# Keep-warm products on ones taken out of TensorE's program, apart from the first six, in an eight-layer kernel

### What is the reference?

```python
x = x + attn_a0(layernorm(x))      # a0: softmax attention, 16 heads of 16
x = x + ffn0(layernorm(x))         # f1: one 256x256 product, scaled, with bias
x = x + attn_b0(layernorm(x))      # b0: softmax attention, 4 heads of 64, with biases
x = x + ffn0(layernorm(x))         # f3
x = x + retention(layernorm(x))    # r1: decayed linear attention, ternary weights, two RMS norms
x = x + ffn1(layernorm(x))         # f5: silu(x W1) * (x W3), Hadamard transform, W2; 256 -> 1024 -> 256
x = x + attn_b1(layernorm(x))      # b1: differential attention across the heads of each token
x = x + ffn1(layernorm(x))         # f7
```

### What does the change do?

The numbers of keep-warm calls are set to zero everywhere but at the start of the program: 6 calls remain of 99. Nothing else differs; no wait, buffer or real product is touched.

```diff
-WARM = {"start": 6, "a0": 0, "x": 1, "a0_turned": 3, "a0_tok": 0, "a0_att": 2, "a0_y": 0, "f1": 2, "b0": 7,
-        "b0_turned": 4, "f3": 1, "r1": 7, "r1_half": 0, "r1_first": 1, "r1_each": 0, "f5": 5, "b1": 5,
-        "b1_scores": 12, "b1_turned": 9, "b1_y": 21, "f7": 6}
+WARM = {"start": 6, "a0": 0, "x": 0, "a0_turned": 0, "a0_tok": 0, "a0_att": 0, "a0_y": 0, "f1": 0, "b0": 0,
+        "b0_turned": 0, "f3": 0, "r1": 0, "r1_half": 0, "r1_first": 0, "r1_each": 0, "f5": 0, "b1": 0,
+        "b1_scores": 0, "b1_turned": 0, "b1_y": 0, "f7": 0}
```

### What did one profiled run look like?

How to read it: one execution, slowest core, us unless ns; L and a number is a source line. 1 busy time by engine, 2 the same in 40 slices (tenths; PEclk the granted TensorE clock), 3 DMA queues, 4 the chain that set the end, 5 groups by cost and what they waited for, 6 DMA issues and landing times.

```text
span 214.3 us, 3363 instructions; the slowest of 8 cores (209.7 to 214.3 us)
## 1 busy us (share of the span) xinstructions
PE 184.0 (86%) x1332; PEld 152.3 (71%) x1332; DVE 123.9 (58%) x276; ACT 81.6 (38%) x179; POOL 50.1 (23%) x45
## 2 busy tenths in 40 slices
PE   7399799968778985958897999979994999999994
PEld 6288586636557763848666799858783778889993
DVE  0405675678879977897886253462199355054433
ACT  1193977930044720236133143501239314004431
POOL 4202699801352004692022000040000000020000
PEclk9979958999999999999999699999997556999999
DMA  4988999700000000000000000003750001300001
GB/s 129 289 176 289 118 370 332 200 10 0 0 0 0 3 0 0 0 0 3 0 3 2 0 3 0 0 3 99 148 52 0 0 3 17 81 0 3 0 0 49
DMA packets 20478, 12.76 MB, mean 60 GB/s; under 512 B 11824, under 2 KB 18864, under 8 KB 20464
## 3 DMA queue, kind: packets, MB, share of 16 engines
q1 hardware_dynamic: 16672, 11.04, 20.4%
q10 hardware_dynamic: 3792, 1.52, 3.0%
HBM read 11.25 MB, written 1.31 MB: 59 GB/s over the span
## 4 chain that ended last, share of the span: by engine, by line
PE 55%; DVE 24%; DMA 7%; ACT 7%; issue 4%; POOL 2%; ACTq 0%; POOLq 0%; DVEq 0%
PE SE L970 11%; PE SE L1003 5%; PE O L912 5%; PE O L979 4%; DMA ident<-in_ident 4%; PE XY L1042 4%; PE O L1062 3%; DVE xn L589 3%; DVE bn_parts L577 3%; DVE x L623 2%; ACT big L453 2%; PE SE L933 2%; PE SE L912 2%; PE XY L920 2%; POOL rstd L316 2%
## 5 line engine op out<-in xcount | busy, mean ns | idle before, releaser
L316 POOL TENSOR_TENSOR rstd<-spread_of,half_pow 128x1 f32<-128x1 f32 x16 | 9.5, 592 | 111.5 <-DVE spread_of L583 111.5
L912 PE MATMUL SE<-ones 128*128 128x256 f32 x122 | 33.0, 414 | 1.2 <-POOL ones L331 1.2
L912 PEld LDWEIGHTS SE<-ones 128*128 128x128 f32 x122 | 24.2, 207 | 4.3 <-POOL ones L331 1.2
L912 PE MATMUL O<-ones 128*128 128x256 f32 x74 | 19.0, 417 | 0.0
L920 PE MATMUL XY<-ident,xn 128*128 128x128 f32 x32 | 7.0, 314 | 12.9 <-DVE xn L589 9.5
L912 PEld LDWEIGHTS O<-ones 128*128 128x128 f32 x74 | 15.3, 211 | 3.0 <-issue 0.6
L920 PEld LDWEIGHTS XY<-ident,xn 128*128 128x128 f32 x32 | 3.7, 150 | 17.4 <-DVE xn L589 13.1
L979 PE MATMUL O<-w_high,hid_parts 128*128 128x256 f32 x64 | 13.9, 284 | 0.8 <-DVE hid_parts L667 0.8
L665 DVE TENSOR_TENSOR heads_out<-SE,heads_out 128x256 f32<-128x256 f32 x16 | 6.8, 425 | 12.6 <-ACT heads_out L430 12.3
L970 PE MATMUL SE<-xT_high,w_high 128*128 128x256 f32 x64 | 13.6, 296 | 0.1
L970 PE MATMUL SE<-xT_low,w_high 128*128 128x256 f32 x64 | 13.3, 290 | 0.0
(11 more groups left out here) (226 smaller groups left out, 398.1 us busy)
## 6 DMA issues: line engine op xcount, KB each, us to landing
w_low_raw<-in_w SPq DMA_DIRECT2D x2, 1024.0 KB, 10.8
w_a<-in_w SPq DMA_DIRECT2D x1, 1024.0 KB, 11.8
w_a_q<-in_a_q SPq DMA_DIRECT2D x1, 512.0 KB, 7.7
w_a_k<-in_a_k ACTq DMA_DIRECT2D x1, 512.0 KB, 9.8
ternary_q_raw<-in_r_q SPq DMA_DIRECT2D x1, 512.0 KB, 9.0
ternary_k_raw<-in_r_k SPq DMA_DIRECT2D x1, 512.0 KB, 9.5
ternary_o_raw<-in_r_o SPq DMA_DIRECT2D x1, 512.0 KB, 7.4
x<-in_hidden SPq DMA_DIRECT2D x1, 256.0 KB, 6.4
```

The costliest lines, as they stand in the source:

```text
L316: pool.tensor_tensor(rstd[:, t:t + 1], spread_of[:, t:t + 1], half_pow[:, t:t + 1], ALU.pow).then_inc(sem[f"{p}_rstd"], 1)
L912: pe.matmul(to[:, 0:2 * P], ones[:], ones[:].rearrange("p (a n) -> p a n", a=1).to_broadcast([P, 2, P]), start=True, stop=True)
```

### How long did it take before?

| | us |
|---|---|
| time, median of 2 runs | 223.37 (218.66 to 228.07) |
| the profiled execution: its own time | 216.1 |
| its span on the slowest core (core 5) | 214.3 |
| spans of the 8 cores | 209.7 to 214.3 |
| mean granted TensorE clock of the cores | 0.926 to 0.951 |
| PE busy | 184.0 (86% of the span) |
| of it, products on ones | 52.8 |
| DVE busy | 123.9 (58%) |
| ACT busy | 81.6 (38%) |
| POOL busy | 50.1 (23%) |

### What happened to the run time?

The edit cost 8.3% of the run time.

The changed kernel takes 239.9 us (median of 13 runs, 235.62 to 240.84); the kernel before took 218.89 us (median of 10, 217.51 to 228.07). The ratio is 1.083, with a 95% interval of 1.072 to 1.093; it counts undisturbed runs alone and amounts to 18 us, while the medians of all runs lie 21.0 us apart. The profiled execution took 239.06 us, its span on the slowest core (core 2) is 237.3 us. The median of the eight cores' spans went from 213.1 to 233.4 us.

The account below looks back on a forecast made before the run. One chain of dependent layers, 55% carried by TensorE, so its clock decides; 11 to 13 us lost against 3 gained, 8 to 10 more on about 217 us: 226 us, 8 times in 10 between 218 and 236.

Parts of the forecast that it names:

- The direction: Whole kernel: clock at 0.50 behind each gap costs more than is gained; slower by over 2%, chance 0.76.
- The named rival: Whole kernel: clock mostly falls only where it already does; time stays at about 217 us; within 2%, chance 0.17.
- The price of a dense start: Queries and keys of b0 and r1, and f7's start: each loses 1.3 to 2 us at half clock.
- what a0 and b1 would lose: Attention of a0 and of b1: 1 to 2 us lost each; b1's short output product: about 1 us.
- b0's attention: Attention of layer b0: 1 to 2 us lost to the lower clock.
- short output products: Output products behind the gaps: about 1 us lost each, their number not given.
- The freed time: Calls off the chain: some 3 us, 1.4 us of it ahead of b1's output product, the rest after transposes.
- The few tenths behind each of the eight transposes: After each of eight transposes: at most a few tenths of a us freed, beside the copy out of PSUM.

Follow-up runs that it names:

- the middle: The changed kernel with only the keep-warm calls of f1, b0, f3, r1 and f5 put back; 237.9 us (median of 6).

### Why the forecast had the direction right and the size wrong

**The main cause.** TensorE's real products run at half clock where they ran at full clock. On the slowest cores the same products took 166.2 us instead of 131.2 (158.6 instead of 133.5 in the median of the eight cores), and the median core's span grew from 213.1 to 233.4 us. That it is the clock was shown by a kernel that kept every product on ones but made all but the first six calls 4 columns wide instead of 256: PE was 85% busy, as before, but the clock stayed low, and the median of its six cores that were granted 1.00 in their fast stretches ended at 233.3 us, the changed kernel's median. The Trainium skill, TensorE: Matmul & The Clock Gate, Part 1, describes a clock that is halved by default and released by activity; the two levels of the changed kernel's trace, 0.50 and 1.00, agree with that.

**The direction held.** The forecast said that the clock would stand at half speed at the start of the work behind each gap, and that this would cost more than the freed time gives. It did: all eight stages are longer in the median core. The named rival, that the real work alone would hold the clock so that nothing changed, failed: mean clocks fell from 0.926 to 0.951 down to 0.724 to 0.781.

**The price of a dense start held for two of three.** The forecast set 1.3 to 2 us for each of three dense starts. In the median of the eight cores b0's queries and keys lost 1.7 us (3.7 to 5.4) and f7's first products 1.8 (4.6 to 6.5). r1's queries and keys lost 0.9, since other products stand ahead of them and took part of the cold start; the whole of r1 lost 3.4. On the core that ended last the price was higher: 2.5 us in b0 and 2.1 in f7.

**The step that failed: what a0 and b1 would lose, and terms put at nothing.** The forecast took 226 us, 8 to 10 more than before; measured were 239.9, outside its range of 218 to 236. It put a0's attention at 1 to 2 us and b1 at 2 to 3 us (attention and output product). The median core lost 4.6 us in a0 and 6.3 in b1, together 10.9 against 3 to 5. f5 stood in no term, since its clock was low already; it lost 1.5 us. Before, the clock fell 0.9 us ahead of f5's first product and was back 2.6 us into them; in the changed kernel it fell 4.7 us ahead and was back after 5.5. The other way, b0's attention was put at 1 to 2 us and lost nothing (8.0 us in both), as the clock was back by then. How many short output products stand in the forecast's 11 to 13 us is not said, so that sum cannot be added up again.

**Why a0 and b1.** a0's attention is a long run of score products and transposes, bound partly by ScalarE at full clock. Once the clock has fallen in the wait for the first exponentials, it did not come back for 10 us, and on the core that ended last for 20, though PE shows no idle time; at half clock TensorE sets the pace. With only a0's six calls put back, a0 was 4.5 us shorter between cores held at the same level, 0.81. In b1, medians of the eight cores, the queries and keys went from 3.7 to 5.7 us (in no term of the forecast), the 128 score products from 2.8 to 4.9, the output product of the slowest cores from 0.9 to 2.1. b1's attention took 12.1 us on every core after. It had taken as much on the core whose trace was read for the forecast, but 7.0 us on three of the eight cores and 10.4 on three: one core's trace was taken for all. With the calls of b1 and f7 alone back, these two stages were 7.6 us shorter.

**The slowest core.** The kernel's time is that of the slowest of eight cores, and in 11 of 13 runs at least one core had a mean clock of 0.731 or less; in the traced run only the core with the 20 us spell in a0 has (0.724), the others 0.756 or more. The two runs without such a core took 235.6 and 236.1 us, the others 239.1 to 240.8. The forecast followed one core's chain and had no term for this.

**The freed time was overrated.** Three microseconds were expected to come off the chain. The 21 calls ahead of b1's output product took 11.3 us there on the slowest core; without them norm steps and transfers stand in the same place for 10.4 us, so 0.9 us were freed (1.4 expected), and 0.1 us in the median of the eight cores (10.6 to 10.4). The few tenths behind each of the eight transposes did not show: from the start of the last two transposes to f5's first product it takes 1.25 us with the call and 1.26 us without. The call is gone, but the two transposes take 0.70 us at half clock instead of 0.44, and TensorE then waits for the copy.

**The sum, corrected.** Losses by stage of 4.6, 0.5, 1.7, 0.5, 3.4, 1.5, 6.3 and 2.5 us, net of what was freed, make 21.0 us, against 11 to 13 us lost and 3 us freed in the forecast. Three partial kernels account for it by stage: 6.9 us in the middle, 7.6 in b1 and f7, 4.5 to 6.7 in a0. By the spans of cores granted 1.00 they are 7.3, 8.9 and 5.3 us, of 21.4.

**What stays open.** The clock stayed low in a0 for 20 us on cores where it fell 0.62 us or more before TensorE took up the scores again, and for 10 us where it fell between 0.57 us before and 0.66 us after that moment. That holds for 39 of the 40 traced cores on which a0 had no products on ones of 256 columns (the fortieth fell 1.9 us after, for 7 us), but what sets the moment was not tested. In b1 too, how much of the attention falls under a spell differs from core to core of one program, and whether calls in an earlier stage shift it is not settled.

### What carries over to other kernels?

Price the loss of TensorE's clock by the real products behind each gap, at up to double their time until a row shows that the clock is back; a cold start seen in a kernel that is kept warm need not be the price (f5's spell covered 2.6 us of its products before and 5.5 after). Ask at each stage which engine sets the pace at half clock: a stage that ScalarE bounds can become TensorE's and then lose on every product. Where the time is that of the slowest core, read every core's trace, not one. Products that fill a wait are almost free on the chain (at most 0.9 us for 21 calls here), and PE's busy share does not tell whether they do their work; the granted clock does.
